# A segment sum that carries its shared row through memory: one matmul less per group, one load more, and VectorE's two sums as one

## The chip, the cores and the metric

The kernel runs on one core of one Trainium2 chip. The metric is the device time of one execution in microseconds (us). A core has TensorE (PE), which multiplies matrices and loads its stationary operand (PEld), VectorE (DVE), ScalarE (ACT), GpSimd (POOL) and SyncE (SP); each works through its own queue in order and waits for semaphores. DMA queues are issued from SyncE, ScalarE and GpSimd.

## The reference, cut to what matters

Two layers of a graph network follow each other on 12500 nodes of 160 values and 200000 edges, sorted by their target `dst`. Each layer takes node features, makes messages along the edges and sums them by target node; then comes a residual and a layer norm.

```python
h = gelu(edge_scalar_attr @ Wfc1 / sqrt(8)); h = gelu(h @ Wfc2 / sqrt(64))   # layer 1: one silu layer
w0, w1, w2, w3 = split(h @ Wfc3 / sqrt(64))
gs, gv = f_s[edge_src], f_v[edge_src]                  # gathered rows
mid0 = w0 * gs * y0;  mid1 = w3 * einsum('euc,ec->eu', gv, y1) / sqrt(3)
mid2 = (w1 * gs) * y1;  mid3 = w2 * gv * y0
ns0, ns1, nv2, nv3 = segment_sum(mid0..mid3, edge_dst) / sqrt(num_neighbors)
out = projections of (ns0, ns1), (nv2, nv3);  x = layernorm(x + out)
```

The sum `einsum('euc,ec->eu', gv, y1)` over three components is what the lines called dots compute.

## The kernel before, in words

The edges go in 196 groups of 1024, each of eight tiles of 128 edges, which are worked on in four pairs. Four buffers (UNROLL) hold gathered rows, indices and edge inputs. Layer 0 (L.deep) has two hidden layers on the edge attributes, layer 1 has one.

For each group, SyncE loads indices, y and edge attributes (L394 to L396) once the products of the group four before are done (L442). GpSimd gathers 128 rows of the node features per tile with an indirect DMA (L525), eight per group. TensorE computes hidden layers and, for each pair q, the weights of its edges (edge_weights). VectorE multiplies weights with gathered rows (prods, L1098 to L1104), and between these, for the next group: at q = 0 and 1 it prepares the selection matrices (prep, L1209 to L1226), at q = 2 it multiplies the gathered vectors by y (L1082, it waits for the gathers), at q = 3 it sums the three components. In layer 0 that sum is two additions (L1087, L1093), in layer 1 one reduction (L1090). In layer 0 the operands of these lines lie in SBUF; in layer 1 y and the slots lie in PSUM. TensorE scatters each pair into sums by slot (scatter): a tile may touch at most 16 nodes (SLOTS).

A group's sums become rows as follows. ScalarE evacuates them, TensorE projects them (L856 to L858, after q = 0 of the next group), ScalarE copies the result to zrow (L715), and TensorE places each slot's row in a window of 128 nodes with the matrix place (combine, L959, after q = 2). The window starts at the first node of the group, bases. The group before may have written into that node too, so a second matmul (L961) adds a row of the earlier sum, chosen by the matrix carry. ScalarE copies the result to zsum (L722), and SyncE stores the 128 rows to acc in memory (L435); later stores overwrite the rows beyond the next window's start, so stores are kept in order by a wait for the store before.

SyncE's body for a group is: wait for the products four groups back (L442), three loads, then the store of the group five back (STORE_LAG), and once in four groups the loads of a block of finished nodes (L416, L408). A block's residual, moments and norm (L1131 to L1154) run on VectorE and ScalarE between the groups; in layer 0 TensorE transposes and multiplies a finished block for the next layer (L874, L875, block_mm). Before the loops a check of the indices (worst, limits such as SLOTS - 0.5) chooses between this path and a general one.

## Time and profile before

| | us |
|---|---|
| median of 3 runs | 4120.98 |
| lowest, highest | 4119.90, 4124.44 |
| profiled execution, its time | 4129.46 |
| profiled execution, its span | 4127.8 |

A page of the profile shows one execution. Busy times are those of an engine's own instructions; a matmul in fp32 appears as two records, and the ends of matmuls are modelled. Releasers are inferred from semaphores. The granted clock of TensorE is given as a share of its full 2.4 GHz. Layer 0 runs from about 100 to 2110 us of the span, layer 1 from about 2138 us to the end.

### The profile page before, as it was taken

To read this page: it belongs to the slowest core of one execution; us is meant where nothing else is said; L and a number is where in the kernel's file an instruction comes from. 1 tells how busy PE (TensorE), PEld (TensorE's weight loads), DVE (VectorE), ACT (ScalarE), POOL (GpSimd) and SP (SyncE) were. 2 spreads that over 40 slices of the span, in tenths; PEclk is the share of its full clock that TensorE was granted. 3 is DMA by queue.
4 is the path that set the end of the run, shared out by engine and by line. 5 is a ranking of instruction groups with operands and counts; after the bars stand their busy time and mean duration, and the time that the engine had idled before them with its cause. 6 is when DMAs were issued, how large, how long until landed. Compare 5 with 4: busy or idle time off the path is not lost.

```text
span 4127.8 us, 87510 instructions
## 1 busy us (share of the span) xinstructions
PE 3940.4 (95%) x21590; PEld 2938.8 (71%) x21590; DVE 2780.5 (67%) x9225; ACT 1688.1 (41%) x4698; POOL 3047.1 (74%) x3160
## 2 busy tenths in 40 slices
PE   6999999999999999999989999999999999999998
PEld 5677777777777777777766777767777767677676
DVE  3566767666767767676746766666676666666666
ACT  4244444444444444444433343333334333333433
POOL 4777777777777777777747777777777777777775
PEclk8899999999999999999979999999899998998998
DMA  7533333333333333333323333334333333333333
GB/s 273 156 87 93 88 93 90 91 89 91 90 91 90 92 90 91 93 88 93 88 69 85 92 92 91 92 90 93 89 92 92 91 92 90 93 89 92 92 90 77
DMA packets 388021, 396.28 MB, mean 96 GB/s; under 512 B 187072, under 2 KB 320704, under 8 KB 387968
## 3 DMA queue, kind: packets, MB, share of 16 engines
q0 software_dynamic: 152160, 264.48, 27.1%
q1 hardware_dynamic: 218960, 104.61, 10.4%
q10 hardware_dynamic: 16848, 26.60, 1.7%
q8 instruction: 19, 0.31, 0.0%
q14 instruction: 34, 0.28, 0.0%
HBM read 330.94 MB, written 64.43 MB: 96 GB/s over the span
## 4 chain that ended last, share of the span: by engine, by line
PE 52%; POOL 28%; issue 13%; DMA 3%; DVE 2%; ACT 0%; POOLq 0%; DVEq 0%; ACTq 0%; SPq 0%
PE bank L852 51%; POOL gath L525 28%; DMA gath<-f,ints 2%; DMA xT<-in_xT 1%; DVE dots L1090 1%; DMA f<-two 0%; DVE prod L1104 0%; DVE prod L1098 0%; DVE stats L1139 0%; PE bank L874 0%; PE bank L875 0%; DVE prod L1101 0%; DVE mv L1143 0%; POOLq L145 0%; ACT two L827 0%
## 5 line engine op out<-in xcount | busy, mean ns | idle before, releaser
L525 POOL DMA_INDIRECT gath<-f,ints x3128 | 3002.8, 960 | 997.9 <-issue 967.7
L852 PEld LDWEIGHTS bank<-sel,prod 128*128 128x128 f32 x12512 | 1688.7, 198 | 642.2 <-DVE prod L1104 205.1
L852 PE MATMUL bank<-sel,prod 128*128 128x64 f32 x12512 | 1642.8, 276 | 132.7 <-DVE prod L1104 114.6
L852 PE MATMUL bank<-weights,h 128*128 128x384 f32 x3128 | 1391.3, 528 | 0.0
L1098 DVE TENSOR_TENSOR prod<-bank,gath 128x256 f32<-128x256 f32 x1564 | 661.9, 423 | 728.3 <-PE bank L852 699.1
L852 PEld LDWEIGHTS bank<-weights,h 128*128 128x128 f32 x3128 | 513.3, 196 | 360.8 <-issue 247.9
L722 ACT ACTIVATE zsum<-bank 128x161 f32<-128x161 f32 x392 | 120.0, 306 | 1105.5 <-PE bank L852 1084.5
L1101 DVE TENSOR_TENSOR prod<-bank,gath 128x192 f32<-128x192 f32 x1564 | 543.3, 347 | 0.0
L624 ACT ACTIVATE h<-bank 128x512 f32<-128x512 f32 x588 | 351.2, 597 | 432.8 <-PE bank L852 424.6
L852 PE MATMUL bank<-ea,weights 32*128 32x512 f32 x784 | 450.9, 655 | 7.1 <-DMA ea<-in_ea 4.1
L617 ACT ACTIVATE zA<-bank 64x128 f32<-64x128 f32 x1568 | 427.6, 273 | 23.2
L1082 DVE TENSOR_TENSOR gy<-gath,bank 128x768 f32<-128x768 f32 x196 | 186.6, 952 | 247.4 <-DMA gath<-f,ints 246.6
L1104 DVE TENSOR_TENSOR prod<-bank,dots 128x64 f32<-128x64 f32 x1564 | 334.8, 214 | 0.0
L609 ACT ACTIVATE zB<-bank 96x128 f32<-96x128 f32 (+1 forms) x784 | 211.7, 270 | 275.0 <-PE bank L852 266.6
L1082 DVE TENSOR_TENSOR gy<-gath,ysb 128x768 f32<-128x768 f32 x196 | 187.9, 959 | 182.8 <-DMA gath<-f,ints 182.8
L715 ACT ACTIVATE zrow<-bank 128x161 f32<-128x161 f32 x392 | 119.9, 306 | 395.1 <-PE bank L852 392.8
L852 PEld LDWEIGHTS bank<-weights,zA 128*128 128x128 f32 x1568 | 232.4, 204 | 0.0
L852 PE MATMUL bank<-weights,zA 128*128 128x97 f32 (+1 forms) x1568 | 230.8, 273 | 0.0
L852 PE MATMUL bank<-h,weights 128*128 128x512 f32 x392 | 213.6, 627 | 0.7 <-ACT h L624 0.7
L852 PE MATMUL bank<-weights,zB 128*128 128x161 f32 x784 | 209.5, 351 | 4.5 <-ACT zA L617 4.4
L1090 DVE TENSOR_REDUCE dots<-gy 128x256 f32<-128x768 f32 x196 | 200.5, 1023 | 0.0
L852 PE MATMUL bank<-zrow,place 128*128 128x161 f32 (+1 forms) x784 | 196.4, 333 | 0.5 <-ACT zrow L715 0.5
(83 smaller groups left out, 2836.5 us busy)
## 6 DMA issues: line engine op xcount, KB each, us to landing
gath<-f,ints POOLq DMA_INDIRECT x3128, 2.9
acc<-zsum SPq DMA_DIRECT2D x392, 80.5 KB
rows_in<-acc SPq DMA_DIRECT2D x98, 161.0 KB, 2.3
ea<-in_ea SPq DMA_DIRECT2D x196, 64.0 KB
xn<-in_x POOLq DMA_DIRECT2D x14, 560.0 KB, 6.3
f<-two ACTq DMA_DIRECT2D x14, 560.0 KB, 6.9
base<-base SPq DMA_DIRECT2D x14, 560.0 KB
xT<-base SPq DMA_DIRECT2D x49, 160.0 KB, 3.0
```

What stands on the lines that cost most here:

```text
L525: nc.gpsimd.indirect_dma_start(g_out, None, f_dram[l][:, :], bass.IndirectOffsetOnAxis(ap=idx, axis=0)).then_inc(done, 16)
L609: last = nc.scalar.activation(by_tile(cols, zB[rows, :]), cols(aggB_ps[rows, :], c), ACT.Copy)
L617: last = nc.scalar.activation(by_tile(cols, out), cols(bank_a[rows, :], c), ACT.Copy)
L624: return nc.scalar.activation(out, ps[:, :], L.func, scale=fan_in ** -0.5)
L715: nc.scalar.activation(zrow[:, :], z_ps[:, 0:ZW], ACT.Copy).then_inc(e["z"], 1)
L722: nc.scalar.activation(zsum[:, g.b, :], z_ps[:, 0:ZW], ACT.Copy).then_inc(e["zsum"], 1)
L852: return nc.tensor.matmul(out, lhsT, rhs, start=start, stop=stop)
L1082: return nc.vector.tensor_tensor(gy[:, :, :].rearrange("p t (c u) -> p t c u", c=3), rows[:, :, 0:DV].rearrange("p t (c u) -> p t c u", c= ...
L1090: return nc.vector.tensor_reduce(out, gy[:, :, :].rearrange("p t (c u) -> p t u c", c=3), AXX, ALU.add)
L1098: nc.vector.tensor_tensor(out[:, :, 0:P].rearrange("p h (k u) -> p h k u", k=2), w3[:, :, 0:P].rearrange("p h (k u) -> p h k u", k=2), row ...
L1101: nc.vector.tensor_tensor(out[:, :, P:P + DV].rearrange("p h (c u) -> p h c u", c=3), w3[:, :, P:P + MV].unsqueeze(2).to_broadcast([P, 2, ...
L1104: return nc.vector.tensor_tensor(out[:, :, P + DV:PN], w3[:, :, P + MV:WN], dot, ALU.mult)
```

## The change

The matmul with carry goes. In its place zrow gets a 128th row, which holds no slot any more but the row of acc that the two groups share: SyncE loads it (load_carry) once the store of the group before has landed, and the matrix place puts that row at the window's start. For this, slot_col is multiplied by a mask that is 1 on all partitions but the last; the guard allows a tile one node less; zrow has two buffers, and TensorE waits for the load (carried) in combine. SyncE's body begins with the store and the load of the row, ahead of its wait for the products. In layer 0 the sum of three components is one reduction, as in layer 1. The general path takes the new shapes over.

```diff
-        self.dots = 3 if n == 0 else 2
+        self.dots = 2
...
-        carry = sb("carry", [P, UNROLL, P])
+        mask = sb("mask", [P, 1])
-        zrow = sb("zrow", [P, ZW])
+        zrow = sb("zrow", [P, 2, ZW])
...
                 sp.wait_ge(e["zsum"], g.times(1, 1))
                 sp.sem_inc(e["tick"], 1)
-                if g.has(-1):
-                    sp.wait_ge(e["stored"], g.times(16, 0))
-                    sp.sem_inc(e["tick"], 1)
                 sp.dma_start(acc_dram[L.n][bass.ds(row, P), :], zsum[:, g.b, :]).then_inc(e["stored"], 16)
+
+            def load_carry(g):
+
+                row = sp.value_load(bases[0:1, g.at()], min_val=0, max_val=N_NODES)
+                sp.wait_ge(e["stored"], g.times(16, 0))
+                sp.sem_inc(e["tick"], 1)
+                sp.dma_start(zrow[P - 1:P, g.b % 2, :], acc_dram[L.n][bass.ds(row, 1), :]).then_inc(e["carried"], 16)
 
             def body(g):
                 b = g.b
+                if g.j is None and g.c == 0:
+                    sp.dma_start(zrow[P - 1:P, 0, :], zeros[P - 1:P, 0:ZW]).then_inc(e["carried"], 16)
+                if g.j is not None or g.c >= STORE_LAG:
+                    store(g.plus(-STORE_LAG))
+                    load_carry(g.plus(1 - STORE_LAG))
                 if g.has(-UNROLL):
 
                     sp.wait_ge(e["prods"], g.times(PAIRS, -PAIRS * (UNROLL - 1)))
...
-                if g.j is not None or g.c >= STORE_LAG:
-                    store(g.plus(-STORE_LAG))
                 blk = block_at(g, LATE, 3)
...
             for c in range(GROUPS - STORE_LAG, GROUPS):
                 store(G(None, c))
+                if c + 1 < GROUPS:
+                    load_carry(G(None, c + 1))
...
-                nc.scalar.activation(zrow[:, :], z_ps[:, 0:ZW], ACT.Copy).then_inc(e["z"], 1)
+                used = pairs_of(g) * 2 * SLOTS if last_group(g) else P - 1
+                if used < P - 1:
+                    nc.scalar.activation(zrow[used:P - 1, g.b % 2, :], zeros[used:P - 1, 0:ZW], ACT.Copy)
+                nc.scalar.activation(zrow[0:used, g.b % 2, :], z_ps[0:used, 0:ZW], ACT.Copy).then_inc(e["z"], 1)
...
                 pe.wait_ge(e["z"], g.times(1, 1))
-                rows = slice(0, pairs_of(g) * 2 * SLOTS)
-                last = mm(z_ps[:, 0:ZW], place[rows, g.b, :], zrow[rows, :], True, not g.has(-1))
-                if g.has(-1):
-                    last = mm(z_ps[:, 0:ZW], carry[:, g.b, :], zsum[:, (g.b - 1) % UNROLL, :], False, True)
-                last.then_inc(e["combined"], 1)
+                pe.wait_ge(e["carried"], g.times(16, 16))
+                mm(z_ps[:, 0:ZW], place[:, g.b, :], zrow[:, g.b % 2, :]).then_inc(e["combined"], 1)
...
-                    step(nc.vector.scalar_tensor_tensor(out=slot_col[:, :], in0=ints[:, b, 3 * TILES:NI],
+                    step(nc.vector.scalar_tensor_tensor(out=slot_first[:, :], in0=ints[:, b, 3 * TILES:NI],
                                                         scalar=c_(C_PMOD, 1), in1=window, op0=ALU.add, op1=ALU.subtract))
-                    step(nc.vector.scalar_tensor_tensor(out=carry[:, b, 0:1], in0=window, scalar=c_(C_PART, 1),
-                                                        in1=window_before, op0=ALU.subtract, op1=ALU.is_equal))
                     own(1)
...
                     own(2)
+                    step(nc.vector.tensor_tensor(slot_col[:, :], slot_first[:, :], mask[:, :], ALU.mult))
+                    own(4)
                     step(nc.vector.tensor_scalar(place[:, b, :], c_(C_SLOT, P), slot_col[:, 0:1], None, ALU.is_equal))
                 else:
-                    own(4)
+                    own(3)
...
-                    add = sum_xyz if not L.deep else sum_xy if k == 1 else sum_z
-                    add(dots[:, g.b % 2]).then_inc(e["dots"], 1)
+                    sum_xyz(dots[:, g.b % 2]).then_inc(e["dots"], 1)
...
                             dot(after, q - 2)
-                        if q == 3 and L.deep:
-                            dot(after, 2)
...
+            link(nc.vector.tensor_scalar(mask[:, :], c_(C_PART, 1), P - 1.5, None, ALU.is_lt))
...
-            for a, lim, op in ((0, SLOTS - 0.5, ALU.is_gt), (1, -0.5, ALU.is_lt), (2, 0.5, ALU.is_gt),
+            for a, lim, op in ((0, SLOTS - 1.5, ALU.is_gt), (1, -0.5, ALU.is_lt), (2, 0.5, ALU.is_gt),
```

## Rows read from the trace of the kernel before

**Rows 1.** Busy time of each engine by stretch, TensorE's granted clock (PEclk), DMA.
```profile
1000.00:1400.00 400.00, 398.50 (x2234) 293.47 (x2233) 278.59 (x945) 180.25 (x480) 304.22 (x315) 1.00 0.38 91
...
2600.00:3000.00 400.00, 378.45 (x2077) 286.84 (x2076) 276.98 (x900) 153.84 (x449) 302.76 (x319) 0.93 0.39 91
```

**Rows 2.** Chain of waits in order of time: start, length, what.
```profile
1019.40 28.78 PE bank L852 x156
...
1060.19 28.78 PE bank L852 x156
...
2567.68 2.62 DMA gath<-f,ints
```

**Rows 3.** Groups, 300 to 2000 us: count, busy us, mean ns, idle before by releaser.
```profile
L525 POOL DMA_INDIRECT gath<-f,ints x1335 | 1293.7, 969 | 407.2 <-issue 392.9 <-DMA ysb<-in_y 14.3
...
L1098 DVE TENSOR_TENSOR prod<-bank,gath 128x256 f32<-128x256 f32 x668 | 283.2, 424 | 327.1 <-PE bank L852 317.8
...
L1087 DVE TENSOR_TENSOR dots<-gy 128x256 f32<-128x256 f32 x167 | 69.3, 415 | 0.0
```

**Rows 4.** Groups of instructions, 2300 to 4000 us (layer 1).
```profile
L525 POOL DMA_INDIRECT gath<-f,ints x1357 | 1287.6, 949 | 413.7 <-issue 402.8 <-DVE prod L1104 8.8 <-DMA ysb<-in_y 2.1
...
L1090 DVE TENSOR_REDUCE dots<-gy 128x256 f32<-128x768 f32 x170 | 173.9, 1023 | 0.0
```

**Rows 5.** Timeline of TensorE, one group of layer 0: start us, us, what.
```profile
1013.60 0.44 PE L852 MATMUL bank<-zsum,carry 128*128 128x161 f32 x2
1013.87 0.81 PE L852 MATMUL bank<-weights,h 128*128 128x384 f32 x2
...
1015.44 1.12 PE L852 MATMUL bank<-ea,weights 32*128 32x512 f32 x2
1016.50 0.91 PE L852 MATMUL bank<-weights,h 128*128 128x384 f32 x2
```

**Rows 6.** Timelines of GpSimd and VectorE, layer 0, merged by time.
```profile
1021.31 0.95 POOL L525 DMA_INDIRECT gath<-f,ints  x1 [0.30 <-issue]
1021.40 0.96 DVE L1082 TENSOR_TENSOR gy<-gath,ysb 128x768 f32<-128x768 f32 x1 [0.49 <-DMA gath<-f,ints]
...
1023.82 1.10 POOL L525 DMA_INDIRECT gath<-f,ints  x1 [0.30 <-issue]
...
1028.82 0.68 DVE L1131 SCALAR_TENSOR_TENSOR resid<-rows_in,gain,xT 128x160 f32<-128x160 f32 x2
1028.98 1.06 POOL L525 DMA_INDIRECT gath<-f,ints  x1 [0.30 <-issue]
...
1044.14 0.42 DVE L1087 TENSOR_TENSOR dots<-gy 128x256 f32<-128x256 f32 x1
1044.24 1.14 POOL L525 DMA_INDIRECT gath<-f,ints  x1 [0.30 <-issue]
...
1046.94 1.07 POOL L525 DMA_INDIRECT gath<-f,ints  x1 [0.30 <-issue]
```

**Rows 7.** Timelines of SyncE's queue, ScalarE and TensorE, a group and the end.
```profile
1013.70 0.34 SPq L394 DMA_DIRECT2D ints<-in_ints  x1
1014.15 0.31 ACT L722 ACTIVATE zsum<-bank 128x161 f32<-128x161 f32 x1 [1.56 <-PE bank L852]
...
1023.12 0.49 PE L852 MATMUL bank<-zrow,place 128*128 128x161 f32 x2
...
4105.69 0.33 SPq L435 DMA_DIRECT2D acc<-zsum  x1
4107.51 0.35 SPq L416 DMA_DIRECT2D rows_in<-acc  x1
...
4111.02 0.29 ACT L722 ACTIVATE zsum<-bank 128x161 f32<-128x161 f32 x1
4115.06 0.90 PE L852 MATMUL bank<-zrow,place 64*128 64x161 f32 x2 [0.46 <-ACT zrow L715]
```

**Rows 8.** DMA issues of the page: count, size of each, us to landing.
```profile
rows_in<-acc SPq DMA_DIRECT2D x98, 161.0 KB, 2.3
```

More of the change, by code:

```diff
@@ L63 @@
 PREP = 6
-SPAN_STEPS = 15
+SPAN_STEPS = 16
 PAIR = 2
@@ L373, in build @@
                 "l1", "h1", "l2", "h2", "w", "prods", "scattered", "evac_b", "evac", "prep", "dots",
-                "projected", "z", "combined", "zsum", "stored", "tick", "done", "followed", "y",
+                "projected", "z", "combined", "zsum", "stored", "carried", "tick", "done", "followed", "y",
                 "turn", "g_gathered", "added", "acc_zeroed")}
```

22 lines of the change are left out of this document (7 added, 15 removed).

## The prediction

> **What bounds the kernel now.** I read the table by stretch first, because the two layers have different limits. In layer 0 TensorE is busy for 398.50 of 400 us at full clock, while GpSimd issues 314 to 315 gathers; in layer 1 TensorE is busy for 378.45 us at a clock of 0.93 and GpSimd issues 319 [rows 1]. The chain of waits says the same in order of time: in layer 0 it is TensorE alone, in stretches that recur every 1060.19 - 1019.40 = 40.79 us, which is four groups, 10.20 us for one; in layer 1 the landing of a gather stands in it [rows 2]. The reader should see that layer 0 ends on TensorE and layer 1 on GpSimd.
>
> The groups of instructions then give GpSimd's own pace. In layer 0 a gather takes (1293.7 + 407.2) / 1335 = 1.2741 us with the idle time ahead of it, eight of them 10.19 us [rows 3]; in layer 1 (1287.6 + 413.7) / 1357 = 1.2537 us, eight of them 10.03 us [rows 4]. So GpSimd never rests in either layer. It is merely slower in layer 0, by 0.16 us a group, and ends up at TensorE's pace.
>
> The timelines of VectorE and GpSimd show where that 0.16 us comes from. A gather that starts while VectorE works on an instruction with two inputs in SBUF takes longer: 1.14 us when the first of the two sums (1044.14 to 1044.56) lies over its start at 1044.24, 1.06 us when the residual (from 1028.82) lies over 1028.98, against 0.95 us for one that starts just ahead of such an instruction (1021.31, with the products by y from 1021.40) [rows 6]. In the four groups from 1023.8 to 1064.6 five gathers are stretched, the first 1.10 us long at 1023.82, the last 1.07 us at 1046.94 [rows 6]. They make 0.69 us in all, and 4 x (10.19 - 10.03) = 0.65 us is the whole difference between the layers; three of the five start under one of the two sums and make 0.46 us of it. In layer 1 the sum has one input, and the long gathers are missing.
>
> **The change part by part.**
>
> *One matmul less on TensorE.* The product of carry and the earlier sum starts at 1013.60, and the next multiplication follows at 1013.87 [rows 5]: 0.27 us a group, in a place where TensorE runs without a gap. Four groups come down from 40.79 to 39.71 us, 9.93 us each, if nothing is added. The new wait for the loaded row is an instruction of TensorE's own queue. The trace has it nowhere; its nearest row is the place where several waits stand behind the first hidden multiplication. That takes from 1015.44 to 1016.50 = 1.06 us for 512 columns, where the 0.27 us for 161 columns would make 0.86 us [rows 5]. So the wait costs 0 to 0.20 us a group (a gain is excluded, since it only adds). I take 0.05, near zero, since it stands behind a run of eight short matmuls, during which the queue is ahead. TensorE then needs 9.98 us (9.93 to 10.13).
>
> *The two sums become one reduction, in layer 0.* The first takes 415 ns [rows 3], the second, of the same shape, as much; the reduction takes 1023 ns [rows 4]: 0.19 us more for VectorE in each group. Cover: its first product waits for TensorE 317.8 / 668 = 0.48 us each time [rows 3], so this costs nothing as long as TensorE is the later one. What it gives back is GpSimd's time: the reduction has one input, and in layer 1 gathers beside it keep their pace. That removes 0.46 of the 0.69 us in four groups. The rest (residual, selection) stays or moves.
>
> *The preparation.* A comparison of one column, which made carry, goes, and a multiplication of one column by the mask comes: nothing. But the place matrix now waits for the instruction just ahead of it: 0 to 0.42 us, if that takes as long to come through as a whole sum; I take 0.1 us, since it has one column. The same 0.48 us hide it, at another product. If that cover were gone, the reduction and this wait together would cost 0.3 us a group in layer 0.
>
> *ScalarE* copies 127 rows where it copied 128: nothing.
>
> *The new round trip.* A sum must be stored and its last row loaded before the next group is combined. From the end of the copy to zsum (1014.15 + 0.31) to the next combine at 1023.12 there are 8.66 us [rows 7]. The trip: from the end of zsum to the store's issue about 0.3 us, then the store's landing as the wait behind it shows at the end of layer 1: stored at 4105.69, the load that waits for it issued at 4107.51, 1.82 us [rows 7]; then the load, whose nearest row is the 161 KB load from the same tensor with 2.3 us [rows 8]. That makes 4.4 us; with both transfers half as long again it makes 6.5 us. TensorE's queue behind the wait (weights, the last scatter of the group) would stand still only beyond 8.4 us. Taken: 0.
>
> *SyncE's new order.* Behind the store's wait and the new load now stand the three loads of the next group but three, and a block's loads. They used to go out when the products were done (1013.70); now they go out about 0.3 + 1.8 + 0.5 us after zsum's end at 1014.46, at 1017.1: 3.4 us later. Who waits: the gathers of that group, four on from the one just multiplied; at the old issue GpSimd is two on, and it begins that group at 1028.98 [rows 6, 7], 15 us after the old issue. With 2.3 us of landing 9 us remain. Taken: 0. GpSimd's queue issues nothing new.
>
> *The layers' ends.* The last group is short: zsum starts at 4111.02, the last combine at 4115.06 [rows 7]. Against 0.3 + 4.4 us after its end the load comes about 0.9 us late, against a matmul less on the chain: 0 to 1 us a layer, I take 1 us for both.
>
> **The sum.** In layer 0 the later one of TensorE (39.7 to 40.5 us for four groups, 39.9 taken) and GpSimd sets the pace. GpSimd needs 40.12 us without any stretch and 40.12 + 0.23 = 40.35 us if the hits of residual and selection stay. I take 40.25 us: TensorE alternates between groups with and without block work, so some selections will still lie over a gather's start. 40.79 - 40.25 = 0.54 us; the chain is TensorE's from about 300 to 2095 us, 44 times four groups: 24 us, less 1 us at the ends: 23 us. Layer 1 is paced by GpSimd already and gains nothing: the matmul goes out of TensorE's idle time there. The profiled execution took 4129.46 us (span 4127.8), 0.2% above the median of 4120.98; 23 us of it is 23 us of the median too: **4098 us**. At most GpSimd's whole surplus in layer 0 can go, 1564 x (1.2741 - 1.2537) = 32 us, and the matmul in the 15 groups or so at the start and the ends where TensorE leads, 15 x 0.27 = 4 us: 4085.
>
> **The rivals.**
> 1. *TensorE keeps the bound.* If the wait costs its full 0.20 us, a group takes 10.13 us: 0.07 x 176 = 12 us saved, 4109. For: three waits at one place do show. Against: one wait in a covered place.
> 2. *Other instructions take the sums' place.* The products by y, both selections and the residual have two SBUF inputs too, and GpSimd's gathers may slide until one of them lies over a start in each group, at the old pace: 0 to 6 us saved, 4115 to 4121. For: the products by y start only 0.09 us after a gather's start [rows 6]. Against: they start with a landing, whose distance to GpSimd's own starts the change doesn't touch.
> 3. *The clock falls.* Once TensorE waits for gathers in layer 0, its clock may fall there as it does in layer 1 (0.93 in the mean [rows 1], between the levels of 1.2 and 2.4 GHz); 9.93 / 0.93 = 10.68 us a group, 0.48 x 196 = 94 us slower, 4215. It decides as soon as the mean clock of layer 0 is below 9.98 / 10.20 = 0.98. Against: in layer 0 only some 0.1 us a group would be idle, and a TensorE that runs late has no waits left. The Trainium skill (TensorE: Matmul & The Clock Gate, "A second HAM failure mode: psum-queue depth-cycling") holds that short idle times between groups of matmuls can make the clock swing between its levels; by that rule this rival is what comes, and layer 1's trace agrees with it.
> 4. *The round trip is longer than its cover.* From combine to zsum's end there are 0.9 us without the second matmul; a group takes the trip + 0.9 us, so it is slower than before from a trip of 9.3 us on, and each further us costs up to 392 us. For: two transfers in a row behind other transfers. Against: 4.4 us by the rows.
> 5. *The guard sends it to the general path*, since a tile may now span 15 nodes, not 16. 200000 edges on 12500 nodes put about 8 nodes into a tile of 128: excluded.
>
> **How the numbers follow.** Forecast 0.64 (4088 to 4106), rival 1 0.13, rival 2 0.15, rival 3 0.04, rival 4 0.04. About 0.2% (8 us) can be told from no change. Faster by more: forecast and rival 1, 0.77; within: rival 2, 0.15; slower: rivals 3 and 4, 0.08. The range runs from GpSimd's floor, 4085, to the middle of rival 2, 4118.
>
> **What would show it.** Right: no matmul with carry; layer 0's chain with gathers' landings in it, four groups in 40.1 to 40.4 us; long gathers rarer, none under the reduction; the mean of a gather in layer 0 near 955 ns; TensorE's stretch in layer 0 with a little idle time and a clock near 1.00; layer 1 as before, 319 gathers in 400 us. Wrong: a wait of TensorE for the loaded row; gathers of layer 0 still at 969 ns; a clock below 0.98 in layer 0; GpSimd waiting for the index loads.

## The result, and the profile after

The changed kernel takes 4114.31 us (median of 8 runs, 4106.77 to 4116.73), the kernel before, beside it on the same chip, 4124.80 us (8 runs, 4119.90 to 4130.58): a ratio of 0.9972 [0.9963, 0.9982]. That is 10.5 us less where 23 were forecast. The profiled run, the longest of the eight, took 4116.73 us, with a span of 4115.0.

The busy times of the engines in the two stretches of [rows 1], after the change (PE, PEld, DVE, ACT, POOL, then TensorE's granted clock, DMA share, GB/s):

```profile
1000.00:1400.00 400.00, 396.93 (x2177) 283.31 (x2177) 284.11 (x918) 180.78 (x485) 303.68 (x317) 1.00 0.39 91
2600.00:3000.00 400.00, 377.13 (x1992) 282.87 (x1991) 280.31 (x899) 153.18 (x449) 302.49 (x321) 0.90 0.38 91
```

In layer 0 TensorE has 3 us without work in 400 where it had 1.5, the clock stays at 1.00, and GpSimd issues 317 gathers where it issued 315. The groups of layer 0 (300 to 2000 us: count, busy us, mean ns, idle time before by what ended it), and last the gathers of layer 1 (2300 to 4000 us):

```profile
L535 POOL DMA_INDIRECT gath<-f,ints x1344 | 1291.0, 961 | 409.6 <-issue 397.7 <-DMA ysb<-in_y 11.6 <-DVE prod L1108 0.3
L865 PEld LDWEIGHTS bank<-sel,prod 128*128 128x128 f32 x5376 | 692.3, 192 | 242.5 <-DVE prod L1108 78.2 <-issue 30.9
L1102 DVE TENSOR_TENSOR prod<-bank,gath 128x256 f32<-128x256 f32 x672 | 284.1, 423 | 234.8 <-PE bank L865 219.5 <-DVE dots L1097 8.7
L1097 DVE TENSOR_REDUCE dots<-gy 128x256 f32<-128x768 f32 x168 | 172.0, 1024 | 0.0
L1092 DVE TENSOR_TENSOR gy<-gath,ysb 128x768 f32<-128x768 f32 x168 | 161.1, 959 | 229.7 <-DMA gath<-f,ints 229.7
...
L535 POOL DMA_INDIRECT gath<-f,ints x1360 | 1286.7, 946 | 414.4 <-issue 397.3 <-DVE prod L1108 9.1 <-DMA ysb<-in_y 7.9
```

The gather's mean falls from 969 ns [rows 3] to 961; 955 was forecast. TensorE now waits for VectorE's products (78.2 us at the weight loads of the scatter, 1.4 before), and those wait 219.5 us for TensorE instead of 317.8: the two take turns at being late. From gather to gather with the idle time a gather of layer 0 takes (1291.0 + 409.6) / 1344 = 1.2653 us, eight of them 10.12 us, between the 10.19 of before and the 10.03 of layer 1. The chain of waits in layer 0, which was TensorE alone [rows 2], holds both (start, length, what):

```profile
1010.61 0.95 POOL gath L535
1011.55 0.30 issue
1011.86 3.22 DMA gath<-f,ints
...
1016.85 9.49 PE bank L865 x52
...
1027.41 13.36 PE bank L865 x68
```

The waits of SyncE and GpSimd over the whole span (us in total, times, longest), for the two steps that concern the new round trip and the later index loads:

```profile
SPq L439 <- DMA acc<-zsum: 391.8, 390, 2.4
...
POOL gath L535 <- DMA ysb<-in_y: 24.7, 72, 3.0
```

SyncE waits 1.0 us for each store, 2.4 at most; no wait of TensorE for the loaded row stands in the list, and GpSimd's for the index loads are, from 300 to 2000 us, its usual 0.30 us between two gathers (11.6 us in 38 times).

The end of the profiled execution is longer than before. From the start of the last gather to the end of the span it takes 39.6 us, before 30.4, and TensorE works for 24 us in one piece (4067.5 to 4091.4) at its lower clock of 1.2 GHz. The last stretch of each profile, before and after (the granted clock is the third number from the right):

```profile
4000.00:4127.00 127.00, 106.89 (x601) 81.19 (x600) 79.88 (x267) 46.37 (x139) 74.50 (x79) 0.90 0.33 80
4000.00:4115.00 115.00, 97.48 (x477) 74.64 (x476) 66.60 (x219) 40.42 (x119) 57.77 (x62) 0.78 0.29 71
```

Two more profiles of after, from runs reported below, have ends of 29.2 and 31.1 us. So this length belongs to some executions and not to the change as such; how many of the runs without a profile had it is not known.

Four quantities are compared in what follows, each worked out from the single instructions of a trace: the time from a group's first gather to the next group's, as a mean over groups 20 to 180; the stretch, which is the time of layer 0's 1564 gathers above 0.948 us, put down to the VectorE instruction that runs when a gather starts (gathers over 0.998 us only); the landing, from the end of a group's last gather on GpSimd to the start of the products by y (gy), which wait for it, as the median of the groups in the same place of four; and the lead, by which the first load of a block goes out ahead of the end of the nearest of these last gathers (median; with a minus, behind it). The rows in brackets are second and third profiles of the same kernel.

| Kernel | Layer 0, us per group | Stretch by selection's product, gy, other (us) | Landing: latest of the four places, the others (us) | Lead of the block's first load (us) |
|---|---|---|---|---|
| before | 10.193 | 3.3, 3.4, 28.9 (two sums 19.5) | 1.67, 1.65 | 2.9 |
| after | 10.121 | 14.9, 10.3, 0 | 2.18, 1.63 | 1.1 |
| (after_again) | 10.118 | 15.1, 10.7, 0.1 | 2.17, 1.66 | 1.1 |
| (after_third) | 10.125 | 14.0, 12.4, 0.3 | 2.24, 1.66 | 1.1 |
| sum_only | 10.191 | 31.5, 3.0, 2.0 | 1.63, 1.61 | 2.9 |
| carry_only | 10.268 | 27.3, 6.1, 17.8 (two sums 15.8) | 1.87, 1.61 | 1.8 |
| split_sel | 10.071 | 2.2, 10.5, 0.3 | 2.17, 1.62 | 1.3 |
| (split_sel_again) | 10.093 | 3.7, 13.7, 0 | 2.22, 1.66 | 1.1 |
| no_round_trip | 10.062 | 11.6, 1.1, 0 | 1.61, 1.61 | 2.3 |
| (no_round_trip_again) | 10.072 | 16.0, 2.2, 0.1 | 1.78, 1.65 | 2.2 |
| trip2 | 10.106 | 18.0, 4.2, 0.1 | 1.77, 1.68 | -0.5 |
| block_first | 10.095 | 14.5, 4.0, 0.1 | 1.98, 1.66 | 0.05 |
| carry_last | 10.075 | 13.0, 0.8, 0.1 | 1.67, 1.67 | 3.3 |
| (carry_last_again) | 10.073 | 14.1, 0.5, 0.1 | 1.66, 1.65 | 3.3 |
| carry_last_split | 10.064 | 6.6, 3.0, 0.2 | 1.67, 1.67 | 3.4 |

### The profile page after: what moved, and what is told of

It is laid out like the page before. It is cut to its first block, busy times and chain, and to the rows that moved or that the text cites. A ratio compares the mean times of both kernels' runs of the same rounds, so it can differ in the third digit from the quotient of the medians.

```text
span 4115.0 us, 88670 instructions
## 1 busy us (share of the span) xinstructions
PE 3898.7 (95%) x20810; PEld 2848.6 (69%) x20810; DVE 2818.6 (68%) x9029; ACT 1685.5 (41%) x4700; POOL 3028.7 (74%) x3160
## 4 chain that ended last, share of the span: by engine, by line
PE 42%; POOL 30%; issue 15%; DMA 8%; DVE 2%; SPq 1%; ACT 1%; POOLq 0%; DVEq 0%; ACTq 0%
PE bank L865 42%; POOL gath L535 30%; DMA gath<-f,ints 4%; DMA acc<-zsum 2%; DMA ysb<-in_y 1%; DMA xT<-in_xT 1%; DVE prod L1105 1%; DVE prod L1108 0%; DVE prod L1102 0%; DMA f<-two 0%; SPq L395 0%; SPq L440 0%; ACT zsum L735 0%; PE bank L887 0%; PE bank L888 0%
## 5 line engine op out<-in xcount | busy, mean ns | idle before, releaser
L865 PE MATMUL bank<-sel,prod 128*128 128x64 f32 x12512 | 1674.9, 279 | 154.8 <-DVE prod L1108 133.6
L865 PE MATMUL bank<-weights,h 128*128 128x384 f32 x3128 | 1411.2, 534 | 0.0
L865 PEld LDWEIGHTS bank<-weights,h 128*128 128x128 f32 x3128 | 522.9, 200 | 367.0 <-DVE prod L1108 229.8
L1097 DVE TENSOR_REDUCE dots<-gy 128x256 f32<-128x768 f32 x392 | 401.2, 1023 | 0.1
L728 ACT ACTIVATE zrow<-bank 127x161 f32<-127x161 f32 x392 | 119.4, 305 | 421.3 <-PE bank L865 418.0
L865 PE MATMUL bank<-zrow,place 128*128 128x161 f32 x784 | 197.0, 334 | 1.5 <-ACT zrow L728 1.5
```

Source lines behind the costliest of these rows:

```text
L728: nc.scalar.activation(zrow[0:used, g.b % 2, :], z_ps[0:used, 0:ZW], ACT.Copy).then_inc(e["z"], 1)
L865: return nc.tensor.matmul(out, lhsT, rhs, start=start, stop=stop)
L1097: return nc.vector.tensor_reduce(out, gy[:, :, :].rearrange("p t (c u) -> p t u c", c=3), AXX, ALU.add)
```

## The experiments

The ratio of each run is to the kernel before, run beside it on the same chip, with its 95% interval.

**Each half alone.** sum_only is the kernel before with one reduction in layer 0 instead of the two sums:

```diff
-        self.dots = 3 if n == 0 else 2
+        self.dots = 2
...
-    order = [...] + ["gy", "gd1", "gd2"]
+    order = [...] + ["gy", "dots"]
...
-                        if q == 3 and L.deep:
-                            dot(after, 2)
...
-                    add = sum_xyz if not L.deep else sum_xy if k == 1 else sum_z
-                    add(dots[:, g.b % 2]).then_inc(e["dots"], 1)
+                    sum_xyz(dots[:, g.b % 2]).then_inc(e["dots"], 1)
...
```

> The kernel before with one part of the change: the two additions of layer 0 become the one reduction; the matmul with carry stays. Theory (in layer 0 the later one of TensorE and GpSimd sets the pace, and TensorE's work is as before): TensorE keeps layer 0 at 10.19 to 10.20 us a group, no gather starts under a sum, but others will be stretched in their place since GpSimd is held at TensorE's pace; time within 3 us of before (ratio 0.999 to 1.001). Rival (the sums' stretch of the gathers set the pace): a group 10.08 to 10.12 us, some 15 us less (0.996 to 0.997).

Measured: 4123.55 us, 0.999 [0.9981, 0.9999]. Its groups of layer 0:

```profile
L525 POOL DMA_INDIRECT gath<-f,ints x1335 | 1293.8, 969 | 406.8 <-issue 398.6 <-DMA ysb<-in_y 8.2
...
L1090 DVE TENSOR_REDUCE dots<-gy 128x256 f32<-128x768 f32 x167 | 171.2, 1025 | 0.0
```

No gather is stretched under the reduction, and yet the mean is 969 ns as before: the selection's product has taken the sums' place, with 31.5 us instead of 3.3, and the table's three numbers make 36.5 us together where they made 35.6. TensorE's work is the same and keeps the pace at 10.19 us; GpSimd, which is a little early, is stretched until it keeps step. Layer 0 is as long as before; in the profile it is layer 1 that is shorter, by some 4.5 us, and its code is that of before (its pace is in the last section). So an amount of stretch read while another engine is the bound is no price; it fills slack.

carry_only is the other half: after, with the two sums of before in layer 0.

```diff
-        self.dots = 2
+        self.dots = 3 if n == 0 else 2
...
-                    sum_xyz(dots[:, g.b % 2]).then_inc(e["dots"], 1)
+                    add = sum_xyz if not L.deep else sum_xy if k == 1 else sum_z
+                    add(dots[:, g.b % 2]).then_inc(e["dots"], 1)
...
+                        if q == 3 and L.deep:
+                            dot(after, 2)
...
```

> The changed kernel with the two additions of layer 0 put back; the row that two groups share comes by a load and the matmul with carry is gone. Theory: TensorE needs 9.93 us a group and waits for GpSimd, whose gathers are stretched by the sums, the selection and the products by y: 10.12 to 10.19 us a group, ratio to before 0.998 to 1.000, slower than the changed kernel by 2 to 12 us. Rival (the matmul alone brings the gain, the sums nothing): as the changed kernel, 10.12 us, 0.997.

Measured: 4139.51 us, 1.0027 [1.0016, 1.0037]: slower, which no theory had. In its timelines of VectorE and GpSimd (merged by time), the selection's product and the first sum both lie over a gather's start:

```profile
1013.38 0.68 DVE L1234 TENSOR_TENSOR sel<-sel,ysb 128x512 f32<-128x512 f32 x1
1013.44 1.44 POOL L535 DMA_INDIRECT gath<-f,ints  x1 [0.30 <-issue]
...
1040.38 0.41 DVE L1097 TENSOR_TENSOR dots<-gy 128x256 f32<-128x256 f32 x1
1040.49 1.13 POOL L535 DMA_INDIRECT gath<-f,ints  x1 [0.30 <-issue]
```

The gathers are stretched by 51.2 us in all, and a group takes 10.268 us. Our reading, which no run isolates, is that TensorE without the matmul with carry no longer holds GpSimd back, so that VectorE and GpSimd slide past each other until more gathers are hit. A smaller part is TensorE's clock, which fell to 1.2 GHz three times in this layer, for 27 us in all (last section): the 37 groups from a fall to 110 us behind it take 10.354 us each, the others 10.243, still more than before. One half alone is worth nothing in layer 0, the other makes the kernel 10.8 us slower (4128.68 us was the kernel before beside them), and together they are 10.5 us faster: the reduction is what makes the missing matmul pay.

**The instructions that still stretch.** one_input is after with the selection's product and gy of layer 0 as multiplications by 1.0, with one input in SBUF; the product by y is left out there. The selection's part (gy's is like it):

```diff
-                    step(nc.vector.tensor_tensor(
...
-                        sel[:, d, :, NB - 1, :].unsqueeze(2).to_broadcast([P, TILES, NB - 1, SLOTS]),
-                        (ysb[:, b] if L.deep else y_ps).unsqueeze(3).to_broadcast([P, TILES, NB - 1, SLOTS]), ALU.mult))
+                    if L.deep:
+                        step(nc.vector.tensor_scalar(
...
+                            sel[:, d, :, NB - 1, :].unsqueeze(2).to_broadcast([P, TILES, NB - 1, SLOTS]),
+                            1.0, None, ALU.mult))
...
```

> The changed kernel, but in layer 0 the selection (L1228) and the products by y (L1092) are multiplied by 1.0 instead of by y, so each has one tensor input; the product by y is left out there. Theory (GpSimd sets layer 0's pace, and what is left of its surplus are gathers stretched by these two instructions): gathers of layer 0 at 945 to 950 ns as in layer 1, a group 10.00 to 10.04 us, 14 to 20 us less than the changed kernel (ratio to before 0.992 to 0.994). Rival (TensorE with its new wait, or the round trip through memory, holds layer 0 at 10.12 us): time as the changed kernel, 0.997.

Measured: 4112.44 us, 0.9964 [0.9950, 0.9977], five runs from 4098.98 to 4118.65; the profile is of the shortest, with 10.077 us a group in layer 0 and 10.0 us of stretch still under these two instructions. The group rows say why they are no clean test: the same shapes now take 428 ns for 681 and 576 for 959.

```profile
L1245 DVE TENSOR_SCALAR gy<-gath 128x768 f32<-128x768 f32 x169 | 97.3, 576 | 234.0 <-DMA gath<-f,ints 233.9
...
L1229 DVE TENSOR_SCALAR sel<-sel 128x512 f32<-128x512 f32 x168 | 71.9, 428 | 0.0
```

sel_after_sum moves the selection's product behind the reduction, to the group's last pair:

```diff
-                        if q < 2:
-                            prep(after, q)
-                        else:
-                            dot(after, q - 2)
+                        if q == 0 or q == 1 and not L.deep:
+                            prep(after, q)
+                        elif q > 1:
+                            dot(after, q - 2)
+                        if q == 3 and L.deep:
+                            prep(after, 1)
```

> The changed kernel with the selection's product (L1228) of layer 0 moved behind the reduction at q = 3, where it follows the gathers' landing and lies between two starts of gathers. Nothing is left out. Theory: the selection's 15 us of stretch go, and most of the 10 us under the products by y, which follow from it: a group 10.02 to 10.06 us, 10 to 18 us less than the changed kernel (ratio to before 0.993 to 0.995). Rival (TensorE or the round trip holds layer 0): as the changed kernel, or slower by the 0.7 us that VectorE now needs ahead of the next group's first products.

Measured: 4137.73 us, 1.0020 [1.0010, 1.0031]: a miss. The product meets gathers there as well (20.9 us of stretch), gy 16.3 us, and a group takes 10.229 us. Part of it is the clock: it fell to 1.2 GHz six times in layer 0, 6.8 us each; the 70 groups from a fall to 110 us behind it take 10.268 us each, the others 10.199, still 0.08 us more than in after. Why GpSimd's starts slide into the new place was not settled.

split4 and split_sel cut instructions instead of moving them; split_sel the selection's product, into four of two tiles, split4 gy too:

```diff
-                    step(nc.vector.tensor_tensor(
-                        sel[:, d, :, 0:NB - 1, :], ...
+                    y, n = (ysb[:, b], 2) if L.deep else (y_ps, TILES)
+                    for t in range(0, TILES, n):
+                        last = nc.vector.tensor_tensor(
+                            sel[:, d, t:t + n, 0:NB - 1, :], ...
+                    step(last)
```

> After, with the two instructions of layer 0 that stretched GpSimd's gathers most in the trace of after (the selection's product by y, 0.68 us, 14.8 us of stretch in the layer, and the products of the gathered rows by y, 0.96 us, 10.2 us) cut into four of two tiles each. Same work, and some 0.06 us more for each added instruction. Theory (a VectorE instruction with two SBUF inputs that runs when a gather starts stretches it by what is left of the instruction then, less 0.125 us): the left part is at most a quarter, 0.17 or 0.24 us, so a hit costs at most 0.05 to 0.12 us unless the next piece counts as well; layer 0's pitch falls from 10.12 to 10.03 to 10.07 us per group, 10 to 17 us over the layer; ratio to before 0.993 to 0.995. Rival (the next piece goes on blocking where the last one ended): the stretch is that of after and the ratio 0.997 to 0.999.

> After, with only the selection's product of layer 0 cut into four of two tiles each (the products of the gathered rows by y stay whole). Theory: the selection's product is the start of the chain, as its stretch makes the gather late, so that the products by y meet the next start; with it gone most of both stretches go: pitch 10.04 to 10.08 us, ratio to before 0.993 to 0.996. If the two are independent, the 10.2 us of the products by y stay and the ratio is 0.994 to 0.997. Rival (pieces block as the whole does): as after, 0.997 to 0.999.

Measured: split4 4103.26 us, 0.9950 [0.9937, 0.9962]; split_sel 4100.91 us, 0.9945 [0.9933, 0.9958]. split4's profile, of its longest run (4115.14 us; the others 4101.88 to 4105.06), still has 10.108 us a group. In split_sel the selection's stretch falls from 14.9 to 2.2 us, and gy's stays at 10.5: the two are independent, against the theory, which had named this as its other outcome. A second profile (split_sel_again in the table) has 3.7 and 13.7 us. The chain of the first in layer 0 is TensorE's again for 84.1%:

```profile
645.00 28.59 PE bank L865 x150
967.13 28.61 PE bank L865 x150
```

These two pieces lie eight sets of four groups apart: 322.13 / 8 = 40.27 us, the pace that the kernel comes to where the chain is TensorE's. It is 0.13 us a group less than before, half of the matmul's 0.27. The other half is not in the wait for the loaded row. In split_sel the matmul behind combine's starts 0.33 us after it in the median, as the second one of combine did before (1023.12 and 1023.45). It comes back further on, in every second group (those with a block's product, bank<-weights,tT): there the steps from combine to the next projection take 0.31 us more than before, while the other groups keep the whole 0.27 us. TensorE's weight loads wait 159.9 us for VectorE's products from 300 to 2000 us, where they waited 23.6 us, and VectorE's products by y wait longer for the gathers' landing, before (first line) and in split_sel:

```profile
L1082 DVE TENSOR_TENSOR gy<-gath,ysb 128x768 f32<-128x768 f32 x166 | 159.2, 959 | 137.0 <-DMA gath<-f,ints 137.0
L1092 DVE TENSOR_TENSOR gy<-gath,ysb 128x768 f32<-128x768 f32 x169 | 162.3, 960 | 224.5 <-DMA gath<-f,ints 224.5
```

So this pace is not TensorE's alone: it waits for products that wait for gathers, and GpSimd never rests. What would lift it was not tried.

**The trip through memory.** no_round_trip takes the shared row from zeros, with no wait for a store; the earlier group's sum for that row is left out, and each store waits for the one before, as in the kernel before:

```diff
+                if g.has(-1):
+                    sp.wait_ge(e["stored"], g.times(16, 0))
+                    sp.sem_inc(e["tick"], 1)
                 sp.dma_start(acc_dram[L.n][bass.ds(row, P), :], zsum[:, g.b, :]).then_inc(e["stored"], 16)
...
-                row = sp.value_load(bases[0:1, g.at()], min_val=0, max_val=N_NODES)
-                sp.wait_ge(e["stored"], g.times(16, 0))
-                sp.sem_inc(e["tick"], 1)
-                sp.dma_start(zrow[P - 1:P, g.b % 2, :], acc_dram[L.n][bass.ds(row, 1), :])...
+                sp.dma_start(zrow[P - 1:P, g.b % 2, :], zeros[P - 1:P, 0:ZW])...
```

> After, with the shared row's load taken from a block of zeros, with no wait for the store ahead of it; each store then waits for the store before it, as in before. The earlier group's sum for the shared row is left out. Theory (the store, its wait and the load lie within what is left until TensorE needs the row): the time is that of after, ratio to before 0.996 to 0.9985. Rival (the round trip through memory holds TensorE or SyncE's queue back, and is the missing half of the gain): 0.993 to 0.995.

Measured: 4101.59 us, 0.9943 [0.9931, 0.9955]: the theory, and the prediction's step on the round trip with it, seemed to fall. So after, split_sel and no_round_trip were put beside each other on one chip, with trip2, which loads the shared row twice in a row:

```diff
...
+                sp.dma_start(zrow[P - 1:P, g.b % 2, :], acc_dram[L.n][bass.ds(row, 1), :]).then_inc(e["first"], 16)
+                sp.wait_ge(e["first"], g.times(16, 0))
+                sp.sem_inc(e["tick"], 1)
                 sp.dma_start(zrow[P - 1:P, g.b % 2, :], acc_dram[L.n][bass.ds(row, 1), :]).then_inc(e["carried"], 16)
```

> After, unchanged, on the chip and among the runs of the next three. In the profiles of the last batch layer 0 took 10.063 us a group where its chain of waits was 69 to 84% TensorE (shared row from zeros; selection's product cut in four), against 10.116 in the profile of after, where it is 45% TensorE and 46% GpSimd with its issue. Theory (TensorE without the matmul with carry needs 10.06 us, and GpSimd's stretches put some 0.05 us on top in after): 10.09 to 10.13 us in layer 0, ratio to before 0.996 to 0.9975. Rival (the runs of the last batch were fast for their chip, not for their edit): 0.994 to 0.9955, as all four of that batch.

> After with the selection's product of layer 0 cut into four, a second time, beside after itself. Theory: the chain of waits in layer 0 goes back to TensorE at 10.06 to 10.07 us, ratio to before 0.9935 to 0.995, and 5 to 12 us below after on the same chip. Rival: no different from after.

> After with the shared row loaded from zeros without a wait for the store, a second time, beside after itself (the earlier group's sum for the shared row is left out). Theory (the round trip is covered, and layer 0's 10.063 us of the first time were another phase of GpSimd's stretches): within 3 us of after. Rival (the round trip costs some 0.05 us a group by where it puts SyncE's loads, and so the gathers): 6 to 12 us below after.

> After, with the shared row loaded twice, one load waiting for the other: the trip through memory grows from some 4.4 us by 2 us (the lag from a store to the load behind it was 1.94 to 2.03 us in the trace of after) to 6.4 us, and SyncE's other loads start 2 us later. Theory (cover of 8.66 us before TensorE needs the row, 9 us for the loads): within 3 us of after. Rival (the trip or the place of SyncE's loads already costs): 10 us or more above after.

Measured: after 4114.49 us, 0.9975 [0.9966, 0.9984]; split_sel 4102.50, 0.9947 [0.9933, 0.9960]; no_round_trip 4100.67, 0.9946 [0.9932, 0.9959]; trip2 4110.90, 0.9961 [0.9947, 0.9974]. No trip is 13.8 us faster than after, and a longer one is no slower. So the length of the trip seemed not to be what costs. trip2 does not show it by itself, as it also puts the block's loads later (0.5 us behind the end of the last gather, with a landing of 1.77 us); carry_last, below, keeps the trip and does.

**What the trip moves.** The table's column of landings has the answer: in after, in one group of every four, the last gather's landing takes 2.18 us where the others take 1.63; without the trip all four take 1.61 (in its second profile one takes 1.78). The timelines of SyncE's queue, GpSimd and VectorE for such a group of after, merged by time:

```profile
1007.19 0.37 SPq L433 DMA_DIRECT2D acc<-zsum  x1
1009.43 0.29 SPq L440 DMA_DIRECT2D zrow<-acc  x1
1009.99 0.34 SPq L395 DMA_DIRECT2D ints<-in_ints  x1
...
1011.69 0.34 SPq L417 DMA_DIRECT2D rows_in<-acc  x1
1011.86 0.95 POOL L535 DMA_INDIRECT gath<-f,ints  x1 [0.30 <-issue]
1012.21 0.33 SPq L409 DMA_DIRECT2D xT<-base  x1
...
1014.36 0.95 POOL L535 DMA_INDIRECT gath<-f,ints  x1 [0.30 <-issue]
1015.11 0.96 DVE L1092 TENSOR_TENSOR gy<-gath,ysb 128x768 f32<-128x768 f32 x1 [1.69 <-DMA gath<-f,ints]
1015.61 1.27 POOL L535 DMA_INDIRECT gath<-f,ints  x1 [0.30 <-issue]
...
1020.62 0.68 DVE L1228 TENSOR_TENSOR sel<-sel,ysb 128x512 f32<-128x512 f32 x1
1020.93 1.19 POOL L535 DMA_INDIRECT gath<-f,ints  x1 [0.30 <-issue]
```

Behind the store, its wait and the load of the row, the block's two loads (161 and 160 KB) go out at 1011.69 and 1012.21, while the group's last gather (1011.86 to 1012.81) is on its way. gy, which waits for its landing, starts 2.30 us after its end, and so not just after a gather's start but 0.50 us ahead of the next one, at 1015.61, and stretches it to 1.27 us. That the transfers share something fits the Trainium skill (DMA: Bandwidth & Descriptors, "Issuing engines are not separate DMA queues"), which says that transfers run on the same 16 DMA engines and interleave, whichever engine issues them.

Two kernels test it. block_first moves the block's loads alone, ahead of the store; carry_last moves the row's load alone, behind the other loads; carry_last_split adds split_sel's cut. The edits of SyncE's body, block_first and then carry_last:

```diff
+                    blk = block_at(g, LATE, 3)
+                    if blk:
+                        load_block(sp, L.n, blk)
                     store(g.plus(-STORE_LAG))
                     load_carry(g.plus(1 - STORE_LAG))
...
-                blk = block_at(g, LATE, 3)
-                if blk:
-                    load_block(sp, L.n, blk)
```

```diff
                     store(g.plus(-STORE_LAG))
-                    load_carry(g.plus(1 - STORE_LAG))
...
                     load_block(sp, L.n, blk)
+                if g.j is not None or g.c >= STORE_LAG:
+                    load_carry(g.plus(1 - STORE_LAG))
```

> After, with one step of SyncE moved: the loads of the block's sums and base rows (161 and 160 KB, once in four groups) stand ahead of the group's store instead of behind its other loads, so they start some 5 us earlier. The store, the load of the shared row and the group's own loads stay where after has them. In after these two start at 1011.69 and 1012.21 us, while the group's last gather (its end at 1012.80) lands; in this group of every four the products by y start 2.18 us after the gather's end instead of 1.62 to 1.64, and then stretch the next gather. Theory (the two loads collide with that landing): the products by y go back to 1.6 us in all four groups, their stretch falls from 10 to 1 to 2 us, layer 0 falls from 10.12 to 10.06 to 10.08 us a group; ratio to before 0.994 to 0.9955. Rival (the later place of the group's small loads, or the trip of the shared row, does it): as after, 0.997 to 0.998.

> After, with SyncE's load of the shared row (and its wait for the store) moved behind the group's other loads and the block's. Nothing is left out. The other loads start some 2.7 us earlier, as in the kernel with the shared row from zeros (the block's at 1006.95 there), and their issue covers most of the wait for the store, so that the row's load starts 0.6 to 1 us later than in after. Theory (collision of the block's loads with the last gather's landing): layer 0 at 10.06 to 10.08 us a group, ratio to before 0.994 to 0.9955. Rival (what helped without the trip was that nobody waited for the row): as after, 0.997 to 0.998.

> carry_last and the selection's product of layer 0 cut into four of two tiles. Theory (TensorE's own 10.06 us a group is then the bound nearly everywhere in layer 0): 10.06 to 10.07 us, ratio to before 0.9935 to 0.995, at most 3 us below carry_last. Rival (the two gains add, since GpSimd still sets the pace): 0.991 to 0.993.

Measured: block_first 4109.01 us, 0.9947 [0.9934, 0.9960]; carry_last 4107.69, 0.9948 [0.9935, 0.9961]; carry_last_split 4106.89, 0.9941 [0.9929, 0.9953] (the kernel before beside them 4129.78; after did not run on this chip, its ratios on three others are 0.9972, 0.9975 and 0.9969). The times are as the theory had them. In block_first the late landing has gone along with the loads, to another of the four groups, which the theory had not expected (it had it gone):

```profile
1037.72 0.95 POOL L535 DMA_INDIRECT gath<-f,ints  x1 [0.32 <-issue]
1038.77 0.33 SPq L417 DMA_DIRECT2D rows_in<-acc  x1
...
1040.78 0.96 DVE L1092 TENSOR_TENSOR gy<-gath,ysb 128x768 f32<-128x768 f32 x1 [1.11 <-DMA gath<-f,ints]
1041.48 1.08 POOL L535 DMA_INDIRECT gath<-f,ints  x1 [0.30 <-issue]
```

Here the loads start 0.10 us after the gather's end, the landing takes 2.11 us, gy runs only 0.26 us beyond the next gather's start, and that takes 1.08 us. That the delay follows the two loads from one group to another is what shows them to be its cause. The table's last two columns say the same for all kernels: with a lead of 2.9 us or more the latest landing takes 1.63 to 1.67 us, with 2.2 or 2.3 it takes 1.61 or 1.78, with 1.8 1.87, with 1.1 to 1.3 2.17 to 2.24, with 0.05 1.98, and with the loads 0.5 us behind 1.77.

Last, after and carry_last beside each other on one chip, and carry_last_fill, which is carry_last with a matmul of 128 columns more ahead of each pair's edge weights in layer 1, as fill1 is after with the same:

```diff
+                if not L.deep:
+                    mm(w_ps[q % 2][:, 2 * WN:512], h2[:, g.b % 2, q * P:(q + 1) * P], wt[L.n][:, W_W3:W_W3 + 512 - 2 * WN])
                 weights_mm(L, w_ps[q % 2], h2[:, g.b % 2, :], q).then_inc(e["w"], 1)
```

> After, with one more matmul of 128 columns in layer 1 ahead of each pair's edge weights, into columns of the bank that nobody reads (1360 of them, 0.13 to 0.17 us each, 0.55 to 0.7 us of TensorE in a group of 10.0 us in which it has some 0.5 us of idle time and 0.09 of its time at the half clock). It tells whether the half clock of layer 1 (granted 0.90 to 0.93) costs time. Theory (layer 1 is bound by GpSimd's gathers, 10.0 us a group): layer 1 stays within 3 us, and its end can lose at most what after's profile shows (24 us at the half clock after the last gather, some 9 us more than in before); ratio 0.994 to 0.998. Rival (TensorE at the half clock holds layer 1 up often): ratio 0.990 to 0.994. Against both: if the added matmuls make TensorE the bound of layer 1, it is slower than after, 1.00 or above.

> After, unchanged, on the chip of the next two. Theory: ratio to before 0.997 to 0.998, as the two times so far (0.9972 and 0.9975); layer 0 at 10.11 to 10.12 us a group, and the last gather of one group in four landing some 0.55 us later than the others'.

> After with SyncE's load of the shared row behind the group's and the block's loads, beside after on one chip. Theory (the collision of the block's loads with that landing is what the prediction left out): 9 to 13 us below after, ratio to before 0.994 to 0.9955. Rival (the two were measured on different chips and are the same): within 4 us of after.

> carry_last with the added matmuls in layer 1 (128 columns ahead of each pair's edge weights). The added matmuls alone gave 0.995, some 0.002 below after on another chip, without layer 1's pitch in the profile being lower (10.00 us against 10.005). Theory (layer 1 ends on GpSimd, and its clock costs nothing): within 4 us of carry_last. Rival (the half clock of layer 1 costs time, at its end or between): 8 to 12 us below carry_last, ratio to before 0.991 to 0.993.

Measured: fill1 (an earlier chip) 4102.57 us, 0.9950 [0.9937, 0.9963]; after 4115.69, 0.9969 [0.9959, 0.9980]; carry_last 4106.25, 0.9946 [0.9932, 0.9959]; carry_last_fill 4103.26, 0.9938 [0.9925, 0.9952] (the kernel before beside the last three 4127.24). carry_last is 9.4 us faster than after and 21.0 us faster than before. In its timelines the block's loads go out 3.2 and 2.7 us ahead of the end of the group's last gather (1005.28 to 1006.22), which lands in 1.72 us; the row's load goes out 1.0 us after the issue of the block's last one ends:

```profile
1000.70 0.37 SPq L433 DMA_DIRECT2D acc<-zsum  x1
1001.34 0.36 SPq L395 DMA_DIRECT2D ints<-in_ints  x1
...
1003.05 0.33 SPq L417 DMA_DIRECT2D rows_in<-acc  x1
1003.57 0.33 SPq L409 DMA_DIRECT2D xT<-base  x1
1004.89 0.28 SPq L440 DMA_DIRECT2D zrow<-acc  x1
1005.28 0.94 POOL L536 DMA_INDIRECT gath<-f,ints  x1 [0.30 <-issue]
...
1007.78 0.95 POOL L536 DMA_INDIRECT gath<-f,ints  x1 [0.30 <-issue]
1007.94 0.96 DVE L1093 TENSOR_TENSOR gy<-gath,ysb 128x768 f32<-128x768 f32 x1 [1.02 <-DMA gath<-f,ints]
1009.03 0.94 POOL L536 DMA_INDIRECT gath<-f,ints  x1 [0.30 <-issue]
```

The added matmuls lift layer 1's clock; first carry_last, then carry_last_fill, by stretch:

```profile
2600.00:3000.00 400.00, 374.87 (x2010) 281.50 (x2008) 282.43 (x902) 154.58 (x454) 302.77 (x320) 0.91 0.39 92
```
```profile
2600.00:3000.00 400.00, 384.80 (x2323) 297.37 (x2322) 283.17 (x900) 154.49 (x451) 302.46 (x321) 0.98 0.39 91
```

GpSimd issues 321 gathers for 320, and the time is 3.0 us less, inside the intervals: the clock of layer 1 is worth no more than that. Why fill1 alone lay some 0.002 below after, on another chip, stays open; its profile has no long end (31.0 us), and the long end of some executions of after, 9 us in the first profile, is a candidate that no run tested.

## Where the prediction held, and where it failed

The forecast was 23 us, and 10.5 came. By the profiles layer 0 gave 4 x (10.193 - 10.121) = 0.29 us in four groups, some 14 us in the layer, where 0.54 and 24 were forecast. The step that failed is SyncE's new order, put at nothing; beside it the stretch that other instructions cause was taken too small.

- *The bounds* hold: layer 0 ended on TensorE, layer 1 on GpSimd, and GpSimd never rests in either. Layer 1 gained nothing but the spread between executions (below).
- *One matmul less on TensorE.* Taken: 9.98 us a group, 9.93 to 10.13, with 0.05 us for the wait. The wait costs nothing (0.33 us to the next matmul, as before), and yet a group takes 10.07 us where the chain is TensorE's again (split_sel's chain) and 10.064 in carry_last_split. The missing half of the matmul's 0.27 us goes into waits for VectorE's products, a term that the sum doesn't have.
- *The two sums.* The reduction costs VectorE what was said, and nothing is stretched under it. But "The rest (residual, selection) stays or moves" was priced at 0.13 us in four groups (40.25 less 40.12). It measured 25.1 us in the layer's 49 sets of four, 0.51 us in each: the selection's product and gy took the sums' place, as rival 2 had it, though not up to the old pace.
- *The round trip* itself is covered, as taken: with the trip kept, carry_last has the ratio of no_round_trip (0.9948 and 0.9946, and 0.9943 and 0.9946).
- *SyncE's new order* is the step that failed. It counted who waits for the later loads, found 9 us left and wrote "Taken: 0". Indeed nobody waits for them. But the block's two loads also meet another transfer, the group's last gather, make it land 0.55 us late, and turn gy into an instruction that stretches gathers (3.4 us of stretch before, 10.3 after). Put out 2.2 us earlier they give back 9.4 us (after against carry_last on one chip; the paces of layer 0 in the table, 10.121 and 10.073 us for 196 groups, say the same), most of the 12.5 us that were missing.
- *The layers' ends* were taken at 1 us. In the first profile of after the last end is 9.2 us longer than before, with a lower clock; in its two others it is 1.2 us shorter and 0.7 us longer. So this term moves with the execution, which the forecast had not foreseen.
- *The sum.* 40.25 us for four groups was nearly the right pace, and by luck: it was meant as GpSimd's with what stretch is left, and is what TensorE comes to with its waits for products, while after misses it with 4 x 10.121 = 40.48 us. With either of GpSimd's two stretches gone, gy's (carry_last, 40.29 us) or the selection's (split_sel, 40.28 us), it is nearly reached; with both smaller (carry_last_split, 40.26 us) nothing more came. carry_last's gain, 21.0 us, is the forecast's 23 less 2.
- *The clock* of layer 0 stayed at 1.00 in after, in all three profiles, so rival 3 did not come. With 3 us without work in 400 the trace shows no fall, though TensorE does wait. By the rule of the Trainium skill (TensorE: Matmul & The Clock Gate, "A second HAM failure mode: psum-queue depth-cycling") it could have fallen. In carry_only and sel_after_sum it did, and took some 5 us of each.
- Rivals 4 and 5 did not come either. Rival 1's time, 4109 us, is near, but its cause is not: TensorE's wait for the row is not what holds after back.
- The direction, and a gain over 0.2%, were right; the time lies in the range of 4085 to 4118 us but above the forecast's own 4106.

## What to carry to other kernels

When a step moves transfers in a queue, ask not only who waits for them but what else is in flight where they now start; a small load with a wait belongs behind the large loads that don't need it, where their issue hides its wait. A stretch or a wait that is read beside another bound can be slack being filled, and not a price, as in sum_only: take the cause away and the next instruction fills it, until the bound itself moves. Where two engines lie within 1% of each other, it is enough, as here, to free the later one by what separates them, and a second cure for the same engine brings nothing (carry_last_split).

## What the runs showed of the hardware that was not expected

- A VectorE instruction with two inputs in SBUF that runs on for 0.46 us after a gather's start stretched that gather from 0.95 to 1.27 us (gy, after), one for 0.37 us to 1.19 (the selection's product), one for 0.62 us to 1.44 (carry_only): the gather grows by about what is left of the instruction, less 0.13 us. The Trainium skill (GPSIMD Engine Reference, section 1, "Specifications") says that GpSimd shares its SBUF interfaces with VectorE, with contention from instructions with two SBUF inputs or in a 2-port mode; the traces agree on the first, and one_input's faster instructions with one input (428 ns for 681), which still stretch gathers, would fit the second, though no run shows in which mode they ran.
- The gathers' own pace differs between executions of one and the same kernel, without any stretch: layer 1's mean in no_round_trip (first line) and in its second run (last line), 3 ns a gather, some 5 us a layer:

```profile
L535 POOL DMA_INDIRECT gath<-f,ints x1357 | 1287.7, 949 | 413.7 <-issue 403.7 <-DMA ysb<-in_y 6.1 <-DVE prod L1108 4.0
```
```profile
L535 POOL DMA_INDIRECT gath<-f,ints x1359 | 1286.2, 946 | 414.0 <-issue 392.4 <-DMA ysb<-in_y 17.7 <-DVE prod L1108 4.0
```

  Layer 1's 10.03 us of before and 10.005 of after are these two paces, not the change.
- TensorE's clock fell in layer 0 of some variants, most often in two: three times in carry_only (13.7, 6.9 and 6.8 us at 1.2 GHz, the rest at 2.4), six times in sel_after_sum (6.8 us each). In carry_only's first fall the mean clock is 0.89 in a stretch of 60 us, with TensorE busy for 59.33 us of it; shortly ahead of the fall, at 661.0 us, it had waited 0.42 us for VectorE's products. The stretch, and the line of TensorE's timeline:

```profile
640.00:700.00 60.00, 59.33 (x295) 42.89 (x294) 36.98 (x127) 27.00 (x72) 45.99 (x47) 0.89 0.35 86
```
```profile
658.43 1.10 PE L865 MATMUL bank<-sel,prod 128*128 128x64 f32 x8 [0.42 <-DVE prod L1114]
```

  In the three profiles of after no such fall is seen in layer 0.
